# Norm of the second-to-last batch moved behind the last gated layer of a fused attention and feed-forward kernel

## The diff under test

In the stages without a batch p (the last two):

- the output of batch 14 is taken out, normed and added in `on` in place of `stage`, and is stored from there;
- VectorE does so in the last stage, behind the gated layer of batch 15 and the first tile of its first hidden layer, and no longer ahead of that gated layer;
- the first two silus of batch 15 wait for ScalarE's own last write of batch 14 (`g3_done`) and not for the store;
- the copy of batch 15's residual to `x1o` goes from the middle of its gated layer to behind the first four tiles of its first hidden layer;
- the last projections of batches 14 and 15 go token tile by token tile (0, 1, 2, 3, each with all eight k), and not 0 and 2 with seven k, then their last k, then 1 and 3; VectorE takes out the first bank after two tiles, and not after three.

```diff
+        def staged(b):
+            return on[:] if isinstance(b, int) and b == B - 2 else stage
...
             def store(b):
                 sp.wait_ge(out_ready, b + 1)
-                sp.dma_start(batch(out, b), stage).then_inc(out_done, 16)
+                sp.dma_start(batch(out, b), staged(b)).then_inc(out_done, 16)
...
-                if m < 2 and later(b):
+                if m < 2 and isinstance(b, int) and b == B - 1:
+                    act.wait_ge(g3_done, 8 * b)
+                elif m < 2 and later(b):
                     act.wait_ge(out_done, 16 * b)
...
-                        if m == 4:
+                        if m == 4 and a is not None:
                             keep_x1(f)
...
+                if a is None and f is not None:
+                    keep_x1(f)
                 hidden1(f, fast, range(CUT, KF), before_tile)
...
-            def ffn_norm(b, fast):
+            def ffn_norm(b, fast, p):
+                tiles = staged(b)
                 for bank in range(2):
-                    dve.wait_ge(w3_ps, TT * b + 3 + bank)
-                    nc.vector.scalar_tensor_tensor(out=stage[:, 2 * bank:2 * bank + 2, :],
+                    dve.wait_ge(w3_ps, TT * b + (3 + bank if p is not None else 2 + 2 * bank))
+                    nc.vector.scalar_tensor_tensor(out=tiles[:, 2 * bank:2 * bank + 2, :],
...
                 dve.wait_ge(w3_used, 2 * (b + 1))
-                mean_variance(3, b, lambda t: stage[:, t, :])
-                normalise(3, b, lambda t: stage[:, t, :], lambda t: stage[:, t, :], y_done)
+                mean_variance(3, b, lambda t: tiles[:, t, :])
+                normalise(3, b, lambda t: tiles[:, t, :], lambda t: tiles[:, t, :], y_done)
                 dve.wait_ge(y_done, TT * (b + 1))
                 dve.wait_ge(x1_kept, b + 1)
-                nc.vector.tensor_tensor(stage, stage, x1o[:], ALU.add).then_inc(out_ready, 1)
+                nc.vector.tensor_tensor(tiles, tiles, x1o[:], ALU.add).then_inc(out_ready, 1)
...
                 for m in range(CUT):
                     taken(f, fast, 1, m)
+                    if a is None and f is not None and m == 0:
+                        ffn_norm(f - 1, fast, None)
...
-                if f is not None:
-                    ffn_norm(f, fast)
+                if f is not None and (a is None or p is not None):
+                    ffn_norm(f, fast, p)
...
-                if p is not None:
-                    pe.wait_ge(mx_used, 32 * (p + 1) - 1)
+                if p is None:
+                    pe.wait_ge(w3_used, 2 * b)
+                    for t in range(TT):
+                        tile(t, range(KF))
+                    return
+                pe.wait_ge(mx_used, 32 * (p + 1) - 1)
                 for t in (0, 2):
                     tile(t, range(KF - 1))
-                if p is not None:
-                    turn_max(p, 1, b, fast)
+                turn_max(p, 1, b, fast)
```

## What the kernel has to compute

```python
def ffn(x, w1, s1, w2, s2, h1, sh1, h2, sh2, w3, s3):      # _tlin(x, w, s) = einsum('bsi,oi->bso', x, w) * s
    h = silu(_tlin(x, w1, s1)) * _tlin(x, w2, s2)           # 256 -> 1024, the gated layer
    h = gelu(_tlin(h, h1, sh1), approximate=False)          # 1024 -> 1024
    h = gelu(_tlin(h, h2, sh2), approximate=False)          # 1024 -> 1024
    return _tlin(h, w3, s3)                                 # 1024 -> 256, the last projection

x = x + layernorm(attn(layernorm(x), wq, w_down, wk_up, wv_up, wo))
x = x + layernorm(ffn(layernorm(x), ...))                   # x: 16 x 512 x 256, float32
```

## Baseline

| | before |
|---|---|
| median of 3 runs | 2182.69 us (2181.99 to 2186.93) |
| profiled execution, its own time | 2182.98 us |
| span of its profile | 2181.2 us |
| TensorE busy | 2004.3 us, 92% of the span |
| VectorE busy | 1450.9 us, 67% |
| ScalarE busy | 1147.1 us, 53% |
| granted TensorE clock, mean | 0.963 of full speed |

### Its profile

One profiled execution on the slowest core, in us unless ns is written; L12 is line 12 of the kernel. 1 busy time (PEld: TensorE's weight loads), 2 busy tenths in 40 slices (PEclk: granted clock), 3 DMA queues, 4 the chain that ended last, 5 costly groups with the idle time before them and its releaser, 6 DMA issues.

```text
span 2181.2 us, 33398 instructions
## 1 busy us (share of the span) xinstructions
PE 2004.3 (92%) x11808; PEld 916.1 (42%) x11808; DVE 1450.9 (67%) x2924; ACT 1147.1 (53%) x1767; POOL 76.8 (4%) x80
## 2 busy tenths in 40 slices
PE   4858999999999999999999999999999999998987
PEld 2323444434344444435444443534444353443434
DVE  4656776857677685767767576776758577674442
ACT  3453546464554646465464746546474655646433
POOL 1000000000000000000000000000000000000000
PEclk7766999999999999999999999999999999999999
DMA  4230301203030120203011120301102030200000
GB/s 140 69 106 11 73 1 40 44 21 63 20 63 9 38 37 29 54 20 63 10 42 31 29 54 20 63 19 43 21 29 54 20 63 20 52 12 21 1 10 12
DMA packets 60175, 83.24 MB, mean 38 GB/s; under 512 B 7936, under 2 KB 53536, under 8 KB 57376
## 3 DMA queue, kind: packets, MB, share of 16 engines
q1 hardware_dynamic: 59424, 81.01, 15.4%
q10 hardware_dynamic: 640, 1.05, 0.1%
HBM read 52.64 MB, written 26.77 MB: 36 GB/s over the span
## 4 chain that ended last, share of the span: by engine, by line
issue 49%; PE 35%; DVE 9%; ACT 4%; POOL 1%; ACTq 1%; DMA 1%; DVEq 0%; POOLq 0%; SPq 0%
PE ps L1111 15%; PE ps L1070 7%; PE ps L1059 4%; DVE mx L859 2%; PE ps L993 2%; ACT hid_b L473 2%; PE ps L1080 2%; PE ps L976 2%; POOL rs L386 1%; PE ps L1009 1%; PE ps L1207 1%; PE ps L1001 1%; DVE st L637 1%; DVE term L709 1%; ACT hid_a L525 1%
## 5 line engine op out<-in xcount | busy, mean ns | idle before, releaser
L1111 PE MATMUL ps<-hid_b,h_sb 128*128 128x512 f16 x2048 | 481.3, 380 | 0.0
L859 DVE TENSOR_REDUCE mx<-ps 128x2 f32<-128x256 f32 (+3 forms) x512 | 396.5, 819 | 97.0 <-PE ps L1207 96.4
L1111 PE MATMUL ps<-hid_a,h_sb 128*128 128x512 f16 x2048 | 448.8, 380 | 2.4 <-DVE tmp L767 2.4
L550 ACT ACTIVATE tmp<-ps,s_sb 128x512 f32<-128x512 f32 x256 | 175.4, 685 | 505.3 <-PE ps L1111 447.0
L473 ACT ACTIVATE hid_b<-ps 128x1024 f32<-128x1024 f32 (+3 forms) x512 | 326.5, 705 | 97.9 <-PE ps L1059 93.4
L1111 PEld LDWEIGHTS ps<-hid_a,h_sb 128*128 128x128 f16 x2048 | 200.6, 98 | 246.9 <-issue 10.1
L1111 PEld LDWEIGHTS ps<-hid_b,h_sb 128*128 128x128 f16 x2048 | 182.0, 98 | 246.5 <-issue 53.3
L1111 PE MATMUL ps<-turned,w_sb 128*128 128x512 f16 x1024 | 235.2, 381 | 7.5 <-DVE tmp L767 7.5
L1070 PE MATMUL ps<-hid_b,v_sb 128*17 128x512 f32 (+3 forms) x2048 | 195.3, 454 | 45.7 <-ACT hid_b L473 20.4
L758 DVE SCALAR_TENSOR_TENSOR tmp<-tmp,hid_a 128x512 f32<-128x512 f32 x224 | 153.4, 685 | 68.4 <-ACT hid_a L525 68.4
L1207 PE MATMUL ps<-k,q 52*128 52x384 f16 (+7 forms) x1152 | 158.5, 409 | 37.8 <-DVE mx L859 31.3
(11 more groups left out here) (116 smaller groups left out, 1899.9 us busy)
## 6 DMA issues: line engine op xcount, KB each, us to landing
k<-qk_forms SPq DMA_DIRECT2D x84, 128.0 KB, 4.5
qk_forms<-turning SPq DMA_DIRECT2D x28, 384.0 KB, 3.9
q<-qk_forms SPq DMA_DIRECT2D x84, 128.0 KB, 4.3
xt<-in_x SPq DMA_DIRECT2D x16, 512.0 KB, 3.8
hid_a<-in_h SPq DMA_DIRECT2D x16, 512.0 KB, 4.2
x1n<-in_x SPq DMA_DIRECT2D x16, 512.0 KB, 3.8
out<-tmp SPq DMA_DIRECT2D x16, 512.0 KB, 3.0
qk_forms<-turning SPq DMA_DIRECT2D x28, 256.0 KB, 2.1
```

The source lines that it names most:

```text
L550: nc.scalar.activation(tmp[:, m % 2, :], ps[:, m % banks, :], ACT.Gelu, scale=s_sb[:, n, m:m + 1]).then_inc(done, 1)
L859: nc.vector.tensor_reduce(negmax[g // 2][:, 2 * pair:2 * pair + 2, g % 2, t], ps[:, max_bank(u, pair, f):max_bank(u, pair, f) + 2, 0:n], A ...
L1111: last = nc.tensor.matmul(out_, lhs, rhs, start=(k == 0 and n == 0), stop=(k == src.shape[1] - 1 and n == len(pairs) - 1), skip_group_chec ...
```

## Timing with the edit

About level: a run takes 0.49% less time than it did.

The changed kernel takes 2177.43 us, the kernel before in the same comparison 2186.06 us (medians of 20 runs each). The ratio is 0.9951, with a 95% interval of 0.9935 to 0.9967: 0.33 to 0.65% faster. The two medians by themselves differ by 8.63 us, 0.39%, which lies in that range. The profiled execution took 2171.45 us by its own time, and its span is 2169.7 us, against 2182.98 and 2181.2 before.

A forecast was written before the change was run, and what follows sets the result against it. The prediction took TensorE to be held up by batch 14's serial chain of norm, store and silu table load. Its terms, 9.1 + 0.3 + 0.7 - 1.3 = 8.8 us saved, led to 2174 us, 8 times in 10 between 2170.5 and 2178.

The forecast's parts named there:

- The chain is off the path: Batch 15's gated layer: without the 7.53 us wait, first hidden layer starts 16.6 us after its first product, not 25.7; 9.1 saved.
- the copy to the residual buffer: Copy to x1o leaves batch 15's gated layer, which may shorten the gap before the first hidden layer by 0.7 us.
- The table load: ScalarE's silu table load, at 2089.19 before, expected ahead of the gated layer's first tile; no separate size given.
- The cost of the new order: Last projections of batches 14 and 15: TensorE also waits for the last k, 0.65 us each, 1.3 lost.
- The norm in the first hidden layer: Norm of 6.8 us and one eviction move there; TensorE runs four tiles ahead, so nothing was counted.
- The half clock behind the second gap: First hidden layer, after the 2.35 us gap: costs about 2 us, may stay or go; 0.3 entered in the sum.

## Review

### Why the prediction was right, and where its sizes were off

The main cause of the gain is that TensorE no longer stops in the middle of batch 15's gated layer for a chain of batch 14's: norm on VectorE, store, table load on ScalarE. From the gated layer's first product to the first hidden layer's it took 25.68 us before and takes 15.54 us after, 10.14 us less, and the last 110 us as a whole are 10.48 us shorter. Of the 10.14 us, 7.53 were the idle time itself, 0.78 are a shorter gap behind the layer, and most of the other 1.82 was the half clock at which TensorE went on behind the idle time.

- **The chain is off the path.** The prediction put the saving at 9.1 us for the stretch and 0.7 more for the copy to the residual buffer that left the layer, 9.8 together; the traces show 10.14. It had counted 14.2 us for the layer's 64 products, scaled from 24 products in 5.34 us, and they took 13.98.
- **Which half of the chain weighed more.** With the norm (and that copy) put back ahead of the gated layer, but with its own buffer, so that no silu waits for the store, the stretch took 18.87 us. So the store's landing and the table load behind it, with the half clock that their part of the gap brought, were worth 6.81 us of the 10.14, and the place of the norm and of the copy 3.33. With a copy of the same size added back at the copy's old place the stretch grew by 0.80, which leaves 2.53 us for the norm if the two add up. Neither half alone is the cause. No run parts the store from the table load; in the trace of the kernel before, the load starts 3.07 us behind the end of the norm (2086.12 to 2089.19) and takes 1.28.
- **The table load.** It was expected ahead of the first tile, and there it is: 1.28 us at 2073.33, during the projection, where it had stood at 2089.19, behind the store. The Trainium skill, in "ScalarE: Activation LUTs", section "What ACT_TABLE_LOAD costs", gives about 1283 ns for the load and about 1380 ns of drain for every switch. The trace agrees on the load, but shows no such drain: the load starts 0.08 us behind the end of the activation before it (2073.25 to 2073.33), and in the kernel before the silu starts 0.02 us behind the load (2090.47 to 2090.49).
- **The cost of the new order.** In the new order TensorE waits in each of the two last projections for the last of the eight slices k of the hidden features as well; the prediction put this at 0.65 us each time, the wait that the rows showed for the slice before it. With the old order put back the two stretches got shorter by 0.65 and 0.72 us, so the size was right. Two details under it were not: 14 products stand ahead of the last slice (12 and 2 in the rows) and not 16, and the new wait itself is 0.47 us, the rest being busy time (0.39 and 5.63 us in place of 5.85). So without the new order the change gains 1.37 us more in these two stretches.
- **The norm in the first hidden layer.** Nothing was counted for it, and nothing was lost: VectorE spent 7.4 us there, one gelu waited 2.72 us and not 2.10, and TensorE ran all 128 products of the layer in one stretch of 27.80 us.
- **The half clock behind the second gap: the term that was mis-sized.** In the kernel before, the granted clock fell to 0.50 a second time, in the first hidden layer, behind a gap of 2.35 us. The prediction put the loss at about 2 us (the row that it read, 4.4 us at a mean clock of 0.61, comes to 1.7), said it would take a third of it as a gain, and then wrote 0.3 into the sum, which is not even a third. The whole loss went away: the first hidden layer reached the next one after 27.64 us and not 29.33, 1.69 us. Two traces of the kernel before show the fall, 29.33 and 29.32 us. The five traces of kernels without that pair of gaps, one of 7.5 us and then one of 2.36, do not: after a gap of 7.54 us and then one of 1.57 it is 27.64 us, and 27.64 again after two gaps of 2.36 us, after a single one of 2.36 and after a single one of 1.57.
- **Sum.** 9.8 + 0.3 - 1.3 = 8.8 us were forecast; 10.14 + 1.69 - 1.35 = 10.48 us are in the traces. The ratio of 0.9951 (0.9935 to 0.9967) is worth 10.7 us of 2182.69, with an interval of 7.2 to 14.2, and the two medians differ by 8.63 us. The timed runs cannot tell 8.8 from 10.48; the traces can.
- **The forecast of 2174 us** was 3.4 us below the median of 2177.43 us, which lies 0.6 us under the upper end of the stated range. The kernel before was itself 3.4 us slower in the comparison, 2186.06 us and not the 2182.69 from which the prediction started, so by the medians nearly the whole miss is the starting point's and not the gain's, and it took some luck that the range still held the result. The traces put differences between executions ahead of the first gated layer: 17 us lie between the earliest and the latest start of the silu table's first load.

What stays open is which property of the two gaps together brings the clock down in the hidden layer. In the one trace with a long gap and then a shorter second one, the half clock in the gated layer also lasted longer (40 products in 11.00 us, against 10.29 and 10.46), so the length of the second gap and the time since the clock had risen are not told apart.

### What to carry to other kernels

At the end of a software pipeline, where no other batch fills the engines, look for a wait that only stands for reuse of a buffer. In the whole trace of the kernel before ScalarE waits for a store once, in the last stage, and there it cost 6.8 us, 5.2 of TensorE's waiting and the rest at the half clock behind it, because a silu wrote into the memory that was being stored and its table load stood behind the same wait. A free buffer takes the store off the path, and work that nobody waits for is best put where its engine has gaps, 7.4 us of norm in a layer bound by TensorE at no cost. Look for the reverse, too: an order of products that reaches the last operand sooner pays for it, 0.65 and 0.72 us here, where the operands come from engines that run just ahead.

### What the runs showed of the hardware

The cost of a gap of TensorE is more than its length, and not always. Behind the gap of 7.5 us in the gated layer the granted clock was 0.50, and 40 products took 10.29 to 11.00 us in three traces, against 8.81 us for the same 40 at a clock of 1.00 behind a gap of 2.36 us. In the long gap the clock came down while TensorE stood still, some 4 us after its last product in the kernel before (the gap begins at 2084.5). Behind the gap of 2.35 us that followed, ahead of the first hidden layer, it came down within a microsecond after TensorE had resumed at 2104.83, and not in the gap. The stretches with the granted clock, the number in front of the DMA share:

```profile
2088.50:2089.00 0.50, 0.00 (x0) 0.00 (x0) 0.00 (x0) 0.00 (x0) 0.00 (x0) 0.57 0.21 70
2089.00:2092.00 3.00, 0.00 (x0) 0.00 (x0) 0.79 (x2) 2.56 (x4) 0.00 (x0) 0.50 0.00 0
...
2105.00:2105.50 0.50, 0.50 (x4) 0.20 (x3) 0.47 (x2) 0.44 (x1) 0.00 (x0) 1.00 0.00 0
2105.50:2106.00 0.50, 0.50 (x3) 0.24 (x2) 0.50 (x2) 0.00 (x0) 0.00 (x0) 0.64 0.00 0
2106.00:2107.00 1.00, 1.00 (x3) 0.29 (x2) 0.86 (x2) 0.03 (x1) 0.00 (x0) 0.50 0.00 0
```

At 0.50 the products of 512 columns followed one another every 0.43 us. The Trainium skill, in "TensorE: Matmul & The Clock Gate", section "Wait — 56ns, not 53.3ns?", gives 426.7 ns at 1.2 GHz and 215.7 ns at 2.4 GHz for such products; the rows agree, with 0.43 us at 0.50 and 27.64 us for 128, or 0.216 us each, at 1.00.

How early an execution first loads the silu table, a difference of up to 17 us between these traces, goes with the clock before it. From 180 to 220 us the granted clock was 0.74 and 0.75 in the two traces in which the silu table is first loaded before 224 us, 0.65 to 0.67 in the four that load it between 228.3 and 229.4, and 0.50 in the one that loads it at 239.2. No run shows what sets it.
